# The mask of the band's second scores, opened as four products on quarters of the array

## The chip, the core and the metric

The kernel runs on one core of a Trainium2 chip. The metric is the device time of one execution in microseconds (us), the median of three runs. TensorE does the matrix products into PSUM, VectorE (DVE), ScalarE (ACT) and GpSimd (POOL) do the rest, SyncE (SP) issues most transfers. The engines run side by side, each in its own order, and meet only in semaphores.

## What is computed

Six blocks of two transformer layers, one behind the other, on 4096 tokens of 128 numbers. Layer 0 has its feed-forward block (with a full attention inside, and experts) twice and a causal attention between them; layer 1 has a routed feed-forward block twice and a band attention between them:

```python
x = L0_attn_x                                              # (16, 256, 128)
x = x + 0.5 * _L0_ffn_ref(_layernorm(x), ...)
x = x + _L0_attn_ref(_layernorm(x), ...)                   # causal, ALiBi
x = x + 0.5 * _L0_ffn_ref(_layernorm(x), ...)
x = x + 0.5 * _L1_ffn_ref(_layernorm(x), ...)
x = x + _L1_attn_ref(_layernorm(x), ...)                   # the band
x = x + 0.5 * _L1_ffn_ref(_layernorm(x), ...)
```

The change concerns the band attention alone: 16 sequences of 256 tokens, 16 heads of 8 numbers, and a query sees the keys from 32 before it to 31 behind it.

```python
scores = einsum('bhncd,bhnld->bhncl', qc, kb) / sqrt(d)
scores = where((j >= c) & (j < c + WIN), scores, -inf)     # WIN = 64
o = einsum('bhncl,bhnld->bhncd', softmax(scores), vb)
```

## The kernel before

The program is nine phases, one behind the other: full attention, experts, causal and full attention, experts, shared experts with routing, experts, band attention, experts, and the last additions. The band attention is one call of `attention_phase` (line 811). Its heads are taken in eight pairs of groups: a *unit* `u` is two heads, one in partitions 0 to 63 of the operands `c.q` and `c.k`, one in 64 to 127, so that two products of up to 64 rows stand side by side in the array.

Scores are computed twice. The *first scores* (`first`, line 1287) have the queries in the partitions; VectorE takes their row maximum (`first_maximum`, L1144). The negated maximum goes into a row of `c.q` and the *second scores* (`second`, line 1306) have the keys in the partitions, with the maximum already taken off; ScalarE takes their exponential (`exponent`, L1003), and `values` (L1340) multiplies it with the values. In the band, only 160 of 256 queries are within reach of each block of 128 keys, so a unit is 320 columns wide for each of its two heads.

What lies outside the band must get -1e30. For this a score's place in PSUM is *opened* by a product that writes the mask itself (a mask times the identity, `start=True`), and the score products add to it. `masks` (L1284) does this for the band, with one product of 128 rows by 128 and 320 columns for each of the two heads, in the first scores and in the second. The causal kind opens its second scores in another way: `quarters` (L1278) issues four products of 64 rows by 64, one for each quarter of the array. A quarter takes rows 64h to 64h + 63 of the identity and of `c.halves`, and writes 64 partitions of the place of head h; `c.halves` therefore holds each half of the mask twice, in the upper and in the lower 64 partitions.

The engines' order is written out by hand, in bodies `i` of eight steps `u` (the loop at the end of each engine's function). In step `u` TensorE issues first scores of sequence i - 2, second scores of sequence i - 3 or i - 4, and one piece of other work (values in even steps; projections, transposes and the routing's products in odd ones). There is one place in PSUM for first scores and one for second scores: `first` waits for the maximum of the unit before (`first_max`), `second` for the exponential of the unit before (`exp_done`). VectorE takes the maximum of each unit in turn and does the residual additions, normalisations and routing steps between them; `combine` (L403 to L416), about 2 us long, stands between maxima 5 and 6. The constants come by DMA in the first phase (`load_behind`, line 266), and the expert phases wait for them by their count (L1738).

Of the kernel before, what the change touches and what calls it, by code (L numbers as in the profile page):

```python
# [23 lines left out]
BF16 = mybir.dt.bfloat16  # L24
I32 = mybir.dt.int32
U16 = mybir.dt.uint16
# [4 lines left out]
P = 128  # L31
# [6 lines left out]
EXPERTS, FF = 8, 512  # L38
CHUNKS = FF // P
# [19 lines left out]
HALF = P // 2  # L59
# [16 lines left out]
MASK_AT = {"causal": (0, P), "band": (2 * P, 2 * P + 320)}  # L76
# [64 lines left out]
def allocate(nc, ctx, t):  # L141
    c = Chip()

    def sb(name, shape, dt):
        return ctx.enter_context(nc.sbuf_tensor(name, shape, dt))

    c.X = sb("X", [P, TILES, D], F32)
    c.A = sb("A", [P, TILES, D], F32)
    c.token = sb("token", [P, TILES, 2, ROW - D], I32)
    c.gates = sb("gates", [P, TILES, 2], F32)  # L150
    c.bc = sb("bc", [P, CONSTS], F32)
    c.col = sb("col", [P, 9], F32)
    c.wqkv = sb("wqkv", [P, 3, 3 * D], F32)
    c.wo = sb("wo", [P, 3, D], F32)
    c.gw = sb("gw", [P, 2, EXPERTS], F32)
    c.idf = sb("idf", [P, P], F32)
    c.idb = sb("idb", [P, P], BF16)
    c.tri = sb("tri", [P, P], BF16)
    c.ones = sb("ones", [P, P], BF16)
    c.mask = sb("mask", [P, MASKS], BF16)  # L160
    c.after = sb("after", [P, P], BF16)
    c.halves = sb("halves", [P, 2, P], BF16)
    c.mhalf = sb("mhalf", [P, 4], F32)
    c.run = sb("run", [P, EXPERTS], F32)
    c.table = sb("table", [P, 2, TILES + 72], I32)
    c.padrow = sb("padrow", [P, EXPERTS], I32)
    c.b0 = sb("b0", [P, EXPERTS * D], BF16)
    c.b0u = sb("b0u", [P, EXPERTS * P], BF16)
    c.pick = sb("pick", [P, FF], BF16)
    c.three = sb("three", [P, P], BF16)  # L170
    c.bias = sb("bias_part", [EXPERTS + 1, 3, B0], BF16)
    c.ps = ctx.enter_context(nc.psum_tensor("ps", [P, 8, 512], F32))
    c.rows = nc.dram_tensor("rows", (SLOTS, ROW), F32).ap()
    c.outs = nc.dram_tensor("outs", (OUT_ROWS, D), F32).ap()
    c.prefilled = ctx.enter_context(nc.semaphore("prefilled"))

    c.parts = nc.dram_tensor("parts", (DEEP, 2, COPIES, HD, 2, PAIRS * SEQ), BF16).ap()
    c.q = sb("q", [P, DEEP, PAIRS, SEQ], BF16)
    c.k = sb("k", [P, DEEP, PAIRS, SEQ], BF16)
    c.v = sb("v", [P, VDEEP, 2, HEADS, 32], F32)  # L180
    c.brow = sb("brow", [P, 2, D], BF16)
    c.w = sb("w", [P, (EXPERTS + 1) * W1], F32)
    c.stale = []
    c.late = ctx.enter_context(nc.semaphore("late"))
    c.biases = ctx.enter_context(nc.semaphore("biases"))
    c.weights = ctx.enter_context(nc.semaphore("weights"))
    c.shared_weights = ctx.enter_context(nc.semaphore("shared_weights"))
    return c
# [77 lines left out]
def load_behind(nc, c, t, sp, i):  # L266


    if 0 <= i < SEQS:
        piece = slice(i * W0_PIECE, (i + 1) * W0_PIECE)  # L270
        sp.dma_start(c.w[:, piece], t["w0"][:, piece]).then_inc(c.weights, 16)
    if 2 <= i < 5:
        n = i - 2
        sp.dma_start(c.b0[n:n + 1, :].rearrange("a (e n) -> a e n", e=EXPERTS),
                     c.bias[0:EXPERTS, n, FF:B0]).then_inc(c.biases, 16)
        for f in range(CHUNKS):
            at = n * CHUNKS + f
            sp.dma_start(c.b0u[at:at + 1, :].rearrange("a (e n) -> a e n", e=EXPERTS),
                         c.bias[0:EXPERTS, n, f * P:(f + 1) * P]).then_inc(c.biases, 16)
    if i == 5:  # L280
        sp.dma_start(c.after[:, :].bitcast(U16), t["after"]).then_inc(c.biases, 16)
        sp.dma_start(c.halves[:, :, :].bitcast(U16), t["halves"]).then_inc(c.biases, 16)
        sp.dma_start(c.pick[:, :].bitcast(U16), t["pick"]).then_inc(c.biases, 16)
        sp.dma_start(c.mask[:, :].bitcast(U16), t["mask"]).then_inc(c.biases, 16)
        sp.dma_start(c.rows[SPARE:SHARED, :], t["pads"][EXPERTS * P:, :]).then_inc(c.prefilled, 16)
    if i == 15:
        sp.dma_start(c.w[:, EXPERTS * W1:], t["w1"][:, EXPERTS * W1:]).then_inc(c.shared_weights, 16)
# [25 lines left out]
class Phase:  # L313
# [19 lines left out]
    def sb(self, name, shape, dt=F32):  # L333
        return self.ctx.enter_context(self.nc.sbuf_tensor(f"{name}_{self.n}{self.part}", shape, dt))
# [8 lines left out]
def spread(ap, n, at):  # L343

    return ap.unsqueeze(at).broadcast_to([*ap.shape[:at], n, *ap.shape[at:]])
# [465 lines left out]
def attention_phase(nc, c, t, n, parts):  # L811
# [5 lines left out]
    with ExitStack() as ctx:  # L817
# [20 lines left out]
        second_ps, first_ps, pv_ps = c.ps[:, 0:2, :], c.ps[:, 2:4, :], c.ps[:, 4, :]  # L838
# [430 lines left out]
        def _(pe):  # L1269
            reader = {}  # L1270

            def quarters():

                for low in range(2):
                    for h in range(2):
                        rows, to = slice(HALF * h, HALF * h + HALF), slice(HALF * low, HALF * low + HALF)
                        out = second_ps[to, h, :].rearrange("p (b q) -> p b q", b=2)[:, :, 0:P]
                        nc.tensor.matmul(out, c.idb[rows, rows], spread(c.halves[rows, low, :], 2, 1), start=True,  # L1278
                                         stop=False)

            def masks(kind, ps, at):

                for h in range(2):
                    nc.tensor.matmul(ps[:, h, 0:kind.width], c.idb[:, :], c.mask[:, at:at + kind.width], start=True,  # L1284
                                     stop=False)
# [20 lines left out]
            def second(g, u):  # L1306

                kind, r = run_of(g).kind, g % DEEP
                if u == 0:
                    pe.wait_ge(max_in.sem, max_in.after(g))  # L1310
                    if SEQS <= g < SEQS + DEEP:
                        pe.wait_ge(cleared[r].sem, cleared[r].after(0))
                if 8 * g + u > 0:
                    pe.wait_ge(exp_done.sem, exp_done.after(g, u))
                if kind.causal:
                    quarters()
                if kind.band:
                    masks(kind, second_ps, MASK_AT[kind.name][1])
                for kt, lo, count, at in kind.second_pieces:
                    for h in range(2):  # L1320
                        half = slice(HALF * h, HALF * h + SCORE_K)
                        ins = nc.tensor.matmul(second_ps[:, h, at:at + count], c.k[half, r, u, kt * P:(kt + 1) * P],  # L1322
                                               c.q[half, r, u, lo:lo + count], start=kind.full, stop=kind.full or at + count == kind.width)
                ins.then_inc(second_done.sem, 1)
# [265 lines left out]
def moe_phase(nc, c, t, n, layer, shared):  # L1590
# [8 lines left out]
    with ExitStack() as ctx:  # L1599
# [134 lines left out]
        def _(pe):  # L1734
            hidden = hid_done if layer else act_done

            pe.wait_ge(c.weights, 16 * (SEQS + layer * SEQS))
            pe.wait_ge(c.biases, 16 * (3 * (1 + CHUNKS) + 4))  # L1738
            pe.wait_ge(c.shared_weights, 16)
            expert = {b: E for b in range(shared)}  # L1740

            for i in steps:
                if alive(i + 1):
# [7 lines left out]
                    for w in range(ups):  # L1751
# [5 lines left out]
                        for f in range(CHUNKS):  # L1757
                            ins = nc.tensor.matmul(up[w][:, f * P:(f + 1) * P], weights[:, f * P:(f + 1) * P],  # L1758
                                                   xT[:, (i + 1) % 4, :], start=bool(layer),
                                                   stop=bool(layer) or f == CHUNKS - 1)  # L1760
# [7 lines left out]
                if alive(i):  # L1768
# [4 lines left out]
                    for f in range(CHUNKS):  # L1773
                        ins = nc.tensor.matmul(y_ps[i % 2], hidT[:, i % 2, f * P:(f + 1) * P],  # L1774
                                               c.w[:, bass.ds(e * stride + (ups * FF + f * D), D)], start=f == 0,
                                               stop=bool(layer) and f == CHUNKS - 1)
                    if not layer:
                        ins = nc.tensor.matmul(y_ps[i % 2], c.three[:, :], c.b0[:, bass.ds(e * D, D)],  # L1778
                                               start=False, stop=True)
# [70 lines left out]
def lay_out(inputs):  # L1850
# [5 lines left out]
    def half(x):  # L1856


        return (np.ascontiguousarray(x, np.float32).view(np.uint32) >> 16).astype(np.uint16)
# [19 lines left out]
    def down(w):  # L1879
# [4 lines left out]
                         axis=1) for w in ("w1", "w3")]  # L1884
    w1 = np.concatenate([*up, np.concatenate([down(i["L1_ffn_w2_e"]), down(i["L1_ffn_w2_s"].reshape(1, FF, D))],
                                             axis=1)], axis=2).reshape(P, -1)
    q = np.arange(P)
# [16 lines left out]
    def band(lo_q, lo_k, nq, nk):  # L1904
# [3 lines left out]
    causal = np.where(q[None, :] > q[:, None], -BIG, 0.0)  # L1908
    mask = np.concatenate([causal, causal.T, band(0, 0, P, 160), band(P, 96, P, 160),
                           band(0, 0, 160, P).T, band(96, P, 160, P).T], axis=1)  # L1910

    halves = np.stack([np.concatenate([causal.T[HALF * low:HALF * low + HALF]] * 2) for low in range(2)], axis=1)

    def thirds(x):
        x, parts = x.astype(f32), []
        for _ in range(3):
            parts.append((x.view(np.uint32) & np.uint32(0xFFFF0000)).view(f32))
            x = x - parts[-1]
        return np.stack(parts)
# [4 lines left out]
    qpos = np.zeros((2, 2, 6, PAIRS, SEQ), f32)  # L1924
# [12 lines left out]
    for n in range(3):  # L1937
# [6 lines left out]
        "token": token, "pads": pads,  # L1944
        "x": i["L0_attn_x"].reshape(-1, D), "bc": bc, "col": col, "wqkv": wqkv, "wo": wo, "gw": gw, "w0": w0, "w1": w1,
        "b0": biases, "idf": ident, "idb": half(ident),
        "pick": half(pick.reshape(P, FF)), "tri": half(q[:, None] < q[None, :]), "mask": half(mask), "after": half(causal), "halves": half(halves), "qpos": half(qpos), "kpos": half(kpos),
    }
    return {k: np.ascontiguousarray(v) for k, v in out.items()}

# [13 lines left out]
```

## Time and profile before

| | us |
|---|---|
| median of three runs | 2172.04 |
| lowest and highest of the three | 2168.77, 2173.19 |
| the profiled execution | 2172.64 |
| its span, from first to last instruction | 2170.9 |
| TensorE busy (matmuls) | 1781.5 |
| VectorE busy | 1328.1 |
| ScalarE busy | 1064.5 |
| GpSimd busy | 814.8 |

The span is what the profiler saw between the first and the last instruction; the execution takes 1.7 us more. Busy times are sums over stages that have different limits, so no share of the whole span says what bounds a stage. The band attention lies between about 1495 and 1830 us; a line of code can be found there by its tiles, and lines L1302 (products of first scores) and L1322 (of second scores) are used by all three kinds of attention, told apart by their shapes and times. A matmul's duration in a row is modelled and includes the pipeline, so rows overlap; the distance from one start to the next is the better measure of what an operation costs. An operation that is repeated stands as one row with its count, such as x2. In brackets at a row's end stands how long the engine was idle ahead of it, where that was 0.2 us or more, and whose work ended it.

### The profile page before, as it was taken

Reading aid. Unit: us, or ns where it says so; the run is one execution under the profiler, and the core shown is the slowest. Engines: PE = TensorE matmul, PEld = TensorE weight load, DVE = VectorE, ACT = ScalarE, POOL = GpSimd, SP = SyncE. Lnnn points to the kernel's source line nnn. Section 1 sums busy time; section 2 is a strip of 40 time slices with the busy share of each in tenths; the row PEclk is TensorE's granted clock in tenths of the full one; section 3 lists DMA queues with packets and bytes.
Section 4 is the critical chain, followed back from the end, with each engine's and each line's share of the span. In section 5 each row is a group of like instructions: output and inputs, shape, how many; then the busy total and the mean of one; then the engine's idle time right before and its main releaser. Section 6 shows DMA issues by size and latency. Waiting matters only on the chain. (4 is left out here: it accounts for less than half of the span.)

```text
span 2170.9 us, 53199 instructions
## 1 busy us (share of the span) xinstructions
PE 1781.5 (82%) x19230; PEld 1346.1 (62%) x19256; DVE 1328.1 (61%) x4271; ACT 1064.5 (49%) x1898; POOL 814.8 (38%) x1124
## 2 busy tenths in 40 slices
PE   2788875948999988886879969994899994999993
PEld 1354445934666545543878869993355552999993
DVE  4799863226777789985228844443588885234444
ACT  1577762414666677765336634441455542234441
POOL 4455522423232345543336723332245544003331
PEclk8799997968999999998899989996899997999997
DMA  6455421234444334430224211113444431101114
GB/s 140 104 135 132 120 60 46 63 84 96 118 108 111 103 96 115 103 97 19 61 55 123 94 51 48 50 47 89 98 121 126 126 85 46 32 24 49 49 51 130
DMA packets 215881, 184.69 MB, mean 85 GB/s; under 512 B 25393, under 2 KB 190513, under 8 KB 215610
## 3 DMA queue, kind: packets, MB, share of 16 engines
q1 hardware_dynamic: 193144, 148.56, 27.4%
q0 software_dynamic: 13184, 27.42, 3.9%
q10 hardware_dynamic: 9298, 5.31, 0.8%
q8 instruction: 160, 2.62, 0.5%
q14 instruction: 95, 0.78, 0.1%
HBM read 98.71 MB, written 84.62 MB: 84 GB/s over the span
## 5 line engine op out<-in xcount | busy, mean ns | idle before, releaser
L1003 ACT ACTIVATE prob<-ps 128x1024 f32<-128x1024 f32 (+2 forms) x512 | 455.1, 889 | 317.3 <-PE ps L1322 315.1
L1144 DVE TENSOR_REDUCE m<-ps 128x4 f32<-128x1024 f32 (+1 forms) x384 | 417.2, 1086 | 127.0 <-PE ps L1302 123.6
L1726 POOL DMA_INDIRECT outs<-y,x_in x220 | 210.6, 957 | 506.2 <-DVE y L1671 505.6
L1758 PE MATMUL ps<-xT,ws 128*128 128x128 f32 x2896 | 363.5, 277 | 4.1 <-ACT xT L1692 2.0
L1758 PEld LDWEIGHTS ps<-xT,ws 128*128 128x128 f32 x2896 | 351.6, 194 | 3.4 <-issue 1.0
L1653 DVE TENSOR_TENSOR hidT<-sg,ps 128x512 f32<-128x512 f32 x174 | 119.6, 687 | 295.3 <-ACT sg L1680 295.3
L1774 PE MATMUL ps<-w,hidT 128*128 (+1 forms) x2016 | 267.0, 276 | 1.2 <-DVE hidT L1653 1.2
L1340 PE MATMUL ps<-prob,v 128*32 128x256 f32 (+4 forms) x4608 | 250.3, 337 | 0.3
L1774 PEld LDWEIGHTS ps<-w,hidT 128*128 128x128 f32 x2016 | 245.6, 192 | 1.7 <-issue 1.6
L1302 PE MATMUL ps<-k,q 48*128 48x256 bf16 (+2 forms) x2304 | 193.7, 258 | 56.3 <-DVE m L1144 45.5
L1680 ACT ACTIVATE sg<-ps 128x512 f32<-128x512 f32 x174 | 104.0, 598 | 272.4 <-PE ps L1758 272.4
L1322 PE MATMUL ps<-q,k 55*128 55x256 bf16 (+2 forms) x2304 | 186.9, 250 | 29.8 <-DMA q<-mT 20.8
L1302 PEld LDWEIGHTS ps<-k,q 48*128 48x128 bf16 (+1 forms) x2304 | 67.9, 96 | 187.1 <-DVE m L1144 91.2
L1340 PEld LDWEIGHTS ps<-prob,v 128*32 128x32 f32 x4608 | 124.8, 110 | 63.6 <-issue 23.3
L1322 PEld LDWEIGHTS ps<-q,k 55*128 55x128 bf16 x2304 | 82.6, 96 | 106.5 <-issue 36.5
L1284 PE MATMUL ps<-mask,idb 128*128 128x320 bf16 x512 | 117.7, 313 | 26.9 <-DVE m L1144 20.9
L1671 DVE COPY y<-ps 128x128 f32<-128x128 f32 x220 | 62.9, 286 | 119.2 <-PE ps L1778 116.9
L1766 PE MATMUL ps<-idf,x_in 128*128 128x128 f32 x252 | 70.4, 280 | 60.6 <-DMA x_in<-rows 60.6
L1660 DVE COPY ws<-w 128x512 f32 x220 | 91.9, 419 | 39.0 <-issue 27.6
L1139 DVE CUSTOM_DVE_ANT_0 masked<-ps,after 128x128 bf16<-128x128 f32 x256 | 63.9, 287 | 78.9 <-PE ps L1302 78.9
L702 POOL DMA_INDIRECT rows<-rows_6a,s_idx_6a x64 | 64.0, 999 | 93.0 <-DVE gates L682 78.3
L1685 ACT ACTIVATE hidT<-ps 128x512 f32<-128x512 f32 x78 | 46.6, 598 | 98.2 <-PE ps L1758 97.0
(300 smaller groups left out, 3108.7 us busy)
## 6 DMA issues: line engine op xcount, KB each, us to landing
parts<-part SPq DMA_DIRECT2D x128, 192.0 KB
q<-parts SPq DMA_DIRECT2D x128, 192.0 KB, 3.5
k<-parts SPq DMA_DIRECT2D x128, 192.0 KB, 4.5
parts<-part SPq DMA_DIRECT2D x128, 128.0 KB
x_in<-rows SPq DMA_DIRECT2D x220, 66.0 KB, 1.9
parts<-part SPq DMA_DIRECT2D x128, 64.0 KB
w<-in_w SPq DMA_DIRECT2D x16, 384.0 KB, 3.6
w<-in_w SPq DMA_DIRECT2D x16, 256.0 KB, 5.1
```

Source lines behind the costliest of these rows:

```text
L1003: nc.scalar.activation(prob[:, unit % 4, :, 0:width], second_ps[:, :, 0:width], ACT.Exp, scale=SCALE).then_inc(exp_done.sem, 1)
L1144: ins = nc.vector.reduce_max(m[:, :, :, u], first_ps[:, :, 0:kind.first_width].rearrange("p h (t k) -> p t h k", t=2), AX)
L1284: nc.tensor.matmul(ps[:, h, 0:kind.width], c.idb[:, :], c.mask[:, at:at + kind.width], start=True, stop=False)
L1302: ins = nc.tensor.matmul(first_ps[:, h, at:at + count], c.q[half, r, u, qt * P:(qt + 1) * P], c.k[half, r, u, lo:lo + count], start=kind.f ...
L1322: ins = nc.tensor.matmul(second_ps[:, h, at:at + count], c.k[half, r, u, kt * P:(kt + 1) * P], c.q[half, r, u, lo:lo + count], start=kind. ...
L1340: ins = nc.tensor.matmul(pv_ps[32 * h:32 * h + 32, to:to + count], c.v[:, g % VDEEP, kt, 4 * j + h, :], prob[:, (2 * j + h // 2) % 4, h % ...
L1653: nc.vector.tensor_tensor(hidT[:, (i + 1) % 2, :], sg[:, (i + 1) % 2, :], up_ps[(i + 1) % 2][1], ALU.mult).then_inc(hid_done.sem, 1)
L1660: nc.vector.tensor_copy(ws[:, b % 3, w, :], up_weights(expert, w, b)).then_inc(staged[w].sem, 1)
L1680: ins = nc.scalar.activation(sg[:, (i + 1) % 2, :], up_ps[(i + 1) % 2][0], ACT.Silu)
L1726: nc.gpsimd.indirect_dma_start(out=c.outs[:, :], out_offset=bass.IndirectOffsetOnAxis(ap=x_in[:, i % TURN, D:D + 1].bitcast(I32), axis=0), ...
L1758: ins = nc.tensor.matmul(up[w][:, f * P:(f + 1) * P], weights[:, f * P:(f + 1) * P], xT[:, (i + 1) % 4, :], start=bool(layer), stop=bool(l ...
L1774: ins = nc.tensor.matmul(y_ps[i % 2], hidT[:, i % 2, f * P:(f + 1) * P], c.w[:, bass.ds(e * stride + (ups * FF + f * D), D)], start=f == 0 ...
```

## The change

The band's second scores are opened by four products of 64 rows by 64 and 320 columns, as in the causal kind, in place of two products of 128 rows by 128 and 320 columns. The mask for it is a new constant `c.sides`, made on the host from the same mask, each half of it held twice; it comes with one more transfer of 160 KB in the first phase. First scores keep `masks`.

```diff
@@ allocate
+    c.sides = sb("sides", [P, 2, 320], BF16)
@@ load_behind
         sp.dma_start(c.halves[:, :, :].bitcast(U16), t["halves"]).then_inc(c.biases, 16)
+        sp.dma_start(c.sides[:, :, :].bitcast(U16), t["sides"]).then_inc(c.biases, 16)
@@ attention_phase, TensorE
-            def quarters():
+            def quarters(kind):
                 for low in range(2):
                     for h in range(2):
                         rows, to = slice(HALF * h, HALF * h + HALF), slice(HALF * low, HALF * low + HALF)
-                        out = second_ps[to, h, :].rearrange("p (b q) -> p b q", b=2)[:, :, 0:P]
-                        nc.tensor.matmul(out, c.idb[rows, rows], spread(c.halves[rows, low, :], 2, 1), start=True,
-                                         stop=False)
+                        if kind.causal:
+                            out = second_ps[to, h, :].rearrange("p (b q) -> p b q", b=2)[:, :, 0:P]
+                            opening = spread(c.halves[rows, low, :], 2, 1)
+                        else:
+                            out, opening = second_ps[to, h, 0:kind.width], c.sides[rows, low, :]
+                        nc.tensor.matmul(out, c.idb[rows, rows], opening, start=True, stop=False)
...
-                if kind.causal:
-                    quarters()
-                if kind.band:
-                    masks(kind, second_ps, MASK_AT[kind.name][1])
+                if not kind.full:
+                    quarters(kind)
@@ moe_phase, TensorE
-            pe.wait_ge(c.biases, 16 * (3 * (1 + CHUNKS) + 4))
+            pe.wait_ge(c.biases, 16 * (3 * (1 + CHUNKS) + 5))
@@ lay_out
+    seen = mask[:, 2 * P + 320:]
+    sides = np.stack([np.concatenate([seen[HALF * low:HALF * low + HALF]] * 2) for low in range(2)], axis=1)
```

No instruction changes its place. TensorE's order around two steps of a body before (mask is the band's mask, idb the identity; the second L1284 of each pair is the opening of second scores):

```order
L1284 MATMUL ps<-mask,idb 128x320 x2
L1302 MATMUL ps<-k,q 128x160 x4
L1284 MATMUL ps<-mask,idb 128x320 x2
L1322 MATMUL ps<-q,k 128x160 x4
L1368 MATMUL ps<-brow,three 128x256
```

The same with the change, at a like place:

```order
L1289 MATMUL ps<-mask,idb 128x320 x2
L1307 MATMUL ps<-k,q 128x160 x4
L1284 MATMUL ps<-sides,idb 64x320 x4
L1325 MATMUL ps<-q,k 128x160 x4
L1425 MATMUL ps<-idf,o 128x128 x2
```

In all 128 second scores two products have become four, and nothing else of TensorE's order differs.

## Rows read from the trace of the kernel before

**Rows 1.** Busy time (x instructions) by stretch, TensorE's clock, DMA share, GB/s.

```profile
1687.63:1694.73 7.10, 7.10 (x104) 3.97 (x105) 5.39 (x25) 4.04 (x10) 2.03 (x4) 1.00 0.45 131
679.20:689.20 10.00, 9.56 (x168) 5.79 (x166) 7.52 (x34) 5.44 (x9) 3.48 (x4) 1.00 0.33 97
...
1543.00:1546.00 3.00, 3.00 (x24) 0.67 (x14) 1.38 (x4) 0.66 (x2) 1.89 (x2) 0.50 0.03 9
1650.00:1700.00 50.00, 48.31 (x642) 27.35 (x642) 42.88 (x168) 27.45 (x59) 25.45 (x33) 1.00 0.51 135
...
1795.00:1810.00 15.00, 13.23 (x231) 8.04 (x229) 8.03 (x48) 8.85 (x17) 7.92 (x10) 1.00 0.14 44
```

The columns after the stretch and its length are PE, PEld, DVE, ACT and POOL.

**Rows 2.** Timeline of TensorE, a like pass of the band: start, duration, operation.

```profile
1683.78 0.45 PE L1284 MATMUL ps<-mask,idb 128*128 128x320 bf16 x2 [0.82 <-DVE m L1144]
...
1684.40 0.45 PE L1284 MATMUL ps<-mask,idb 128*128 128x320 bf16 x2
1684.78 0.31 PE L1322 MATMUL ps<-q,k 55*128 55x160 bf16 x4
...
1687.63 0.43 PE L1284 MATMUL ps<-mask,idb 128*128 128x320 bf16 x2
...
1701.83 0.45 PE L1284 MATMUL ps<-mask,idb 128*128 128x320 bf16 x2 [0.81 <-DVE m L1144]
```

**Rows 3.** Timeline of TensorE in the causal stage.

```profile
640.28 0.28 PE L1296 MATMUL ps<-after,idb 128*128 128x128 bf16 x2
640.49 0.34 PE L1302 MATMUL ps<-k,q 54*128 54x128 bf16 x6
640.76 0.30 PE L1278 MATMUL ps<-halves,idb 64*64 64x256 bf16 x4
641.00 0.34 PE L1322 MATMUL ps<-q,k 55*128 55x128 bf16 x6
```

**Rows 4.** Page, part 5: the causal openings (busy us, mean ns, idle before).

```profile
L1278 PE MATMUL ps<-halves,idb 64*64 64x256 bf16 x512 | 39.2, 297 | 2.7 <-DMA q<-mT 2.2 <-ACT prob L1003 0.3
```

**Rows 5.** Timeline of VectorE, the same like pass (L1144 takes the maximum).

```profile
1686.67 0.81 DVE L1144 TENSOR_REDUCE m<-ps 128x4 f32<-128x640 f32 x1
...
1692.80 0.82 DVE L1144 TENSOR_REDUCE m<-ps 128x4 f32<-128x640 f32 x1 [0.48 <-PE ps L1302]
...
1694.44 0.17 DVE L611 TENSOR_TENSOR u_6a<-u_6a,bc 128x16 f32<-128x16 f32 x1
1694.73 0.83 DVE L1144 TENSOR_REDUCE m<-ps 128x4 f32<-128x640 f32 x1
...
1697.16 0.25 DVE L511 BATCH_NORM_AGGREGATE r_mv_6a<-r_stats_6a 128x2 f32<-128x6 f32 x2
1697.37 0.82 DVE L1144 TENSOR_REDUCE m<-ps 128x4 f32<-128x640 f32 x1
```

**Rows 6.** Timeline of VectorE, maximum 5 of pass 3 and maximum 6 of pass 14.

```profile
1554.56 0.83 DVE L1144 TENSOR_REDUCE m<-ps 128x4 f32<-128x640 f32 x1 [1.82 <-PE ps L1302]
...
1753.42 0.82 DVE L1144 TENSOR_REDUCE m<-ps 128x4 f32<-128x640 f32 x1 [0.22 <-PE ps L1302]
```

**Rows 7.** Timeline of TensorE, beginning of the band stage.

```profile
1533.17 0.71 PE L1284 MATMUL ps<-mask,idb 128*128 128x320 bf16 x2
1533.81 0.45 PE L1322 MATMUL ps<-q,k 55*128 55x160 bf16 x4
...
1541.05 0.45 PE L1284 MATMUL ps<-mask,idb 128*128 128x320 bf16 x2 [1.77 <-DVE m L1144]
...
1593.56 0.45 PE L1284 MATMUL ps<-mask,idb 128*128 128x320 bf16 x2 [1.00 <-DVE m L1144]
```

**Rows 8.** Timeline of TensorE, behind the last first scores.

```profile
1798.50 0.45 PE L1284 MATMUL ps<-mask,idb 128*128 128x320 bf16 x2 [0.80 <-ACT prob L1003]
```

**Rows 9.** Timeline of SyncE's issues, the first stage: last constants, next transfer.

```profile
119.65 0.62 SPq L285 DMA_DIRECT2D rows<-in_pads x1
127.47 3.01 SPq L903 DMA_DIRECT2D parts<-part  x6
```

More of the change, by code:

```diff
@@ L1946, in lay_out @@
         "b0": biases, "idf": ident, "idb": half(ident),
-        "pick": half(pick.reshape(P, FF)), "tri": half(q[:, None] < q[None, :]), "mask": half(mask), "after": half(causal), "halves": half(halves), "qpos": half(qpos), "kpos": half(kpos),
+        "pick": half(pick.reshape(P, FF)), "tri": half(q[:, None] < q[None, :]), "mask": half(mask), "after": half(causal), "halves": half(halves), "sides": half(sides), "qpos": half(qpos), "kpos": half(kpos),
     }
```

## The prediction

> **What bounds the kernel now.** I read the busy times by stretch first. The band stage is the only one whose work changes, and there the openings that the diff rewrites begin at 1533.17 us [rows 7]. Over 1650 to 1700 us TensorE is busy 48.3 of 50 us and VectorE 42.9, at a granted clock of 1.00 [rows 1]. That says only that both are close to a limit, not which one is. So next I read TensorE's timeline of one pass (a pass is the eight pairs of scores of one sequence; passes count from 1 to 16). The opening of first scores 7 waits 0.82 us for VectorE's maximum, and the same wait stands 18.05 us later with 0.81 [rows 2]. Eight passes, 6 to 13, repeat this. Last I read VectorE's timeline, for where it in turn waits. Before maximum 3 it sits 0.48 us until the products of TensorE are there, and before maximum 4 it is idle from 1694.61 (1694.44 + 0.17) to 1694.73 [rows 5].
>
> So a pass has two parts. From first opening 1 (1687.63) to maximum 4 (1694.73) TensorE is busy 7.10 of 7.10 us and VectorE 5.39 [rows 1]: TensorE sets the pace. From maximum 4 to first opening 7 (1701.83), and on through maximum 8, which ends at 1687.48 (1686.67 + 0.81) just ahead of first opening 1 at 1687.63, VectorE sets it, with one round trip through TensorE in between [rows 2, 5]. A shorter opening is worth something in the first part only.
>
> **The change, part by part.** *The price of one opening.* Now it is two products of 320 columns, 128 rows by 128; from its start to that of the score products behind it pass 0.38 us (1684.40 to 1684.78) [rows 2]. The causal stage of this trace already has openings in the new form, with 256 columns: 0.24 us (640.76 to 641.00) [rows 3]. Its four products are listed as one row of 0.30 us [rows 3], while one of them alone takes a mean of 0.297 [rows 4], so all four run at the same time, not one after another. What 64 more columns cost is not in the trace. The two-product form gives a price per column: two masks of 128 columns take 0.21 us (640.28 to 640.49), two of 320 take 0.38 [rows 2, 3], so 384 columns cost 0.17, or 0.43 ns each (0.417 by the 2.4 GHz of a granted clock of 1.00). Four at once pay 64 x 0.417 = 0.027 only once: 0.236 + 0.027 = 0.263 us, with 0.378 for the old form to the last digit. **The saving is 0.115 us.** Bounds: no price for width leaves 0.236 (saves 0.142); all of it in proportion gives 0.295 (saves 0.083). I take 0.115, since the column price is measured on the same engine and the concurrency on the same form.
>
> *Where it counts.* The kernel has 128 such openings, so 128 x 0.115 = 14.7 us of TensorE's time goes. In each of the eight like passes:
> second openings 1, 2 and 3 lie between first opening 1 and maximum 4, and count in full: 3 x 0.115 = 0.345. VectorE can follow: its idle time before maximum 4 is 0.12, and just 0.115 of it is used up by the third [rows 5].
> The fourth counts little. Maximum 5 starts at 1697.37, when the instruction ahead of it (1697.16 + 0.25) is only ending [rows 5]: VectorE has no more than some 0.04 to give.
> Openings 5 to 8, and the rest of 4, lie beside VectorE's work and lengthen the wait of first opening 7: by its time TensorE is 6 x 0.115 = 0.69 ahead and VectorE 0.385, so the wait grows from 0.82 to about 1.1 us. These 4 openings cost and gain nothing.
> A pass gets shorter by 0.385 us: 8 x 0.385 = 3.1 us.
>
> The other passes, read the same way. In passes 3 to 5 VectorE still waits for TensorE before maximum 5 (1.82 us in pass 3 [rows 6], less in the two behind it), so the fourth opening counts too: 12 x 0.115 = 1.4. In pass 14 the additions that feed the next sequences have ended, VectorE waits 0.22 before maximum 6 [rows 6], and five openings count; in passes 15 and 16 four do: 13 x 0.115 = 1.5. Behind the last first scores there is only the loop opening, products, exponential, next opening: TensorE waits for ScalarE each time (0.80 us before one of them) [rows 8], so all 13 openings that are left count: 1.5. In pass 2 the second scores begin at half clock, where an opening takes 0.64 us (1533.17 to 1533.81) [rows 7]; three openings count, two of them cold. A cold one would save 0.25, but if the clock comes back at its own time, half is lost again: 0.35 together.
>
> *What is added.* One transfer of 160 KB of constants, once, in the first stage. SyncE issues its neighbours there until 120.27 (119.65 + 0.62) and then nothing until 127.47 [rows 9]; an issue like the 0.62 of its neighbour fits in these 7.2 us: nothing. Without that cover it would cost that once. One more count in a semaphore's wait, of transfers long landed: nothing. TensorE gets two products and two weight loads more per opening; no engine waits in a new place, and nothing else moves.
>
> **Sum:** 3.1 + 1.4 + 1.5 + 1.5 + 0.35 = 7.85 us. From the profiled execution's 2172.64 (its span 2170.9 and 1.7 around it) that leaves 2164.8; the median of the runs shown lies 0.6 lower, so 2164.2. With 62 openings counting in full, the bounds of the price give 5.7 us (2166.3) and 9.6 us (2162.4).
>
> **The rivals.** *No gain, because TensorE's instructions are not fed faster.* In its bound stretch TensorE takes 104 products in 7.10 us, one per 0.068; after the change it would be 110 in 6.71, one per 0.061 [rows 1]. If the supply is at its limit, two more products per opening take what the shorter columns give, and the time stays at 2171 to 2172. Against it: the causal stage sustains 168 in 10.00 us, one per 0.060, with openings of this form [rows 1]. It is barely faster, so this is open. The Trainium skill ("TensorE: Matmul & The Clock Gate", section "Wait — 56ns, not 53.3ns?") puts the sequencer's microcode at about 62 ns per matmul when hardware decode is off. By that rule, as an estimate, the two added matmuls cost 0.124 us per opening, more than is saved, and the sum would be about zero; the 0.060 of the causal stage lies slightly under it and so speaks against it.
>
> *All openings count.* If VectorE's limit is softer than I read it (its waits filled by other work), up to 14.7 us go: 2157.3. Against it stands the 0.82 us that TensorE already waits in each like pass [rows 2].
>
> *Slower: the clock.* The longer wait at first opening 7 is the place. After a wait of 1.77 us at 1541.05 the granted clock was 0.50 from 1543 to 1546 [rows 1, 7], where products and opening take 0.64 + 0.38 in place of 0.38 + 0.24, 1.65 times as long. Each us at half clock costs about 0.4. Some 2.5 us of it in every like pass (8 x 2.5 x 0.4 = 8) eat the gain; from there on the kernel is slower. With 6 us per pass it loses 19 and ends at 2183. Against it: a wait of 1.00 us in pass 5 (1593.56) had no such drop, and at 88% busy (13.23 of 15 us) the clock stayed at 1.00 [rows 1, 7]; my wait of 1.1 us is close to the former.
>
> *The opening runs in two pairs, not four at once.* Then 256 columns would need 2 x 0.107 for the columns and hardly anything for the switch; the causal row leaves no room for that, and I fold this into no gain.
>
> **How the numbers follow.** Forecast 0.72, no or little gain 0.15, all openings 0.05, clock 0.08. A measurement of this kernel can tell about 0.2% (4.3 us), so faster means under 2167.7: the forecast with its lower bound lies there but for a rest (0.70 of 0.72), with all openings 0.75. Same: 0.18, from no gain, the rest, and a clock case that only eats the gain. Slower: 0.07. The range goes from 2160.5, a little past the upper price, to 2171.0, which takes in the forecast and half of the no-gain case; about 0.2 is left out.
>
> **What would show it.** Right: openings of second scores to their products 0.26 us and not 0.38; eight like passes of 17.66 us in place of 18.05; the wait at first opening 7 at 1.1 us; VectorE's idle time before maximum 4 nearly gone. The openings' price is wrong if they take 0.30 or more; the supply rival shows as gaps inside the products behind them; the clock rival as a granted clock under 1.00 between 1560 and 1800. If passes shrink by 0.9 us, VectorE never bound them.

## The result and the profile after

| | before | after |
|---|---|---|
| median of twenty runs, us | 2173.15 | 2163.88 |
| lowest and highest | 2168.77, 2184.64 | 2158.45, 2171.93 |
| the profiled execution | 2172.64 | 2168.63 |
| its span | 2170.9 | 2166.8 |

The ratio is 0.9955, with a 95% interval from 0.9943 to 0.9967: between 7.2 and 12.4 us less. The two profiled executions are only 4.1 us of span apart, because code that the change does not touch ran longer ahead of the band in the second one: first opening 1 of pass 1 stands at 1507.04 us before and at 1510.45 after (in two more executions of the changed kernel, below, at 1509.17 and 1505.89). From that opening to the last second scores the band takes 301.09 us before and 294.16 after, 6.9 less.

TensorE's busy time over the whole program falls by 6.7 us, from 1781.5 to 1774.8. That mixes the band with phases whose work is the same and whose sums vary from one execution to the next. The costliest groups by line over 1500 to 1810 us (busy, mean ns of one, idle before) show the openings alone, in the kernel before:

```profile
L1284 PE MATMUL ps<-mask,idb 128*128 128x320 bf16 x512 | 117.7, 313 | 26.9 <-DVE m L1144 20.9 <-DMA k<-parts 3.3 <-ACT prob L1003 2.1
```

and in the changed kernel:

```profile
L1289 PE MATMUL ps<-mask,idb 128*128 128x320 bf16 x256 | 60.5, 321 | 28.9 <-DVE m L1146 25.7 <-DMA k<-parts 3.2
...
L1284 PE MATMUL ps<-sides,idb 64*64 64x320 bf16 x512 | 42.9, 325 | 2.3 <-ACT prob L1005 1.8
```

117.7 us have become 103.4 (60.5 + 42.9): of the 14.7 us of TensorE's work that were to go, 14.3 are gone. Half of it, 6.9 us, left the band's time. Where the other half stayed is read from the timelines.

TensorE's timeline of the changed kernel, in a like pass (first openings 1, 2, 5, 7 and the next 1; one second opening with its products):

```profile
1688.16 0.43 PE L1289 MATMUL ps<-mask,idb 128*128 128x320 bf16 x2 [0.17 <-DVE m L1146]
...
1688.77 0.33 PE L1284 MATMUL ps<-sides,idb 64*64 64x320 bf16 x4
1689.03 0.31 PE L1325 MATMUL ps<-q,k 55*128 55x160 bf16 x4
...
1690.03 0.45 PE L1289 MATMUL ps<-mask,idb 128*128 128x320 bf16 x2
...
1696.71 0.44 PE L1289 MATMUL ps<-mask,idb 128*128 128x320 bf16 x2
...
1701.88 0.45 PE L1289 MATMUL ps<-mask,idb 128*128 128x320 bf16 x2 [0.98 <-DVE m L1146]
...
1705.73 0.43 PE L1289 MATMUL ps<-mask,idb 128*128 128x320 bf16 x2 [0.17 <-DVE m L1146]
```

Three things are to be seen, against [rows 2]. A second opening now takes 0.26 us to its products (1688.77 to 1689.03), where it took 0.38; its four products stand as one row of 0.33 us where one of them takes 0.325 on the mean, so they run at once and not in two pairs. The pass takes 17.57 us (1688.16 to 1705.73), where it took 18.05. And first opening 7 waits 0.98 us, where it waited 0.82; a new wait of 0.17 stands at first opening 1, which came straight after its neighbour before.

VectorE's timeline of the changed kernel, same pass (maxima 3, 4, 5, the instruction ahead of 4, and two between 4 and 5):

```profile
1693.10 0.82 DVE L1146 TENSOR_REDUCE m<-ps 128x4 f32<-128x640 f32 x1 [0.37 <-PE ps L1307]
...
1694.74 0.18 DVE L613 TENSOR_TENSOR u_6a<-u_6a,bc 128x16 f32<-128x16 f32 x1
1694.91 0.83 DVE L1146 TENSOR_REDUCE m<-ps 128x4 f32<-128x640 f32 x1
...
1696.67 0.17 DVE L613 TENSOR_TENSOR u_6a<-u_6a,bc 128x16 f32<-128x16 f32 x1
1696.77 0.48 DVE L504 BATCH_NORM_STATS2 r_stats_6a<-X 128x6 f32<-128x128 f32 x2
...
1697.44 0.81 DVE L1146 TENSOR_REDUCE m<-ps 128x4 f32<-128x640 f32 x1
```

Beside [rows 5], the idle time ahead of maximum 4 is gone (1694.74 + 0.18 is past 1694.91), and the one ahead of maximum 3 is down from 0.48 to 0.37.

First opening 5 of the kernel before, on TensorE's timeline:

```profile
1696.65 0.43 PE L1284 MATMUL ps<-mask,idb 128*128 128x320 bf16 x2
```

Counted from first opening 1 of the pass, the two timelines read so:

| us behind first opening 1 | before | after | less |
|---|---|---|---|
| first opening 2 | 1.99 | 1.87 | 0.12 |
| first opening 3 | 4.45 | 4.21 | 0.24 |
| first opening 4 | 6.37 | 6.01 | 0.36 |
| first opening 5 | 9.02 | 8.55 | 0.48 |
| maximum 5 | 9.74 | 9.28 | 0.47 |
| first opening 7 | 14.20 | 13.72 | 0.48 |
| next first opening 1 | 18.04 | 17.57 | 0.48 |

The gain grows by about one whole opening at a time, four times, and then by nothing. By this count four openings of eight are worth something, where the prediction had three and a third; what lies behind the fourth is told further down.

Busy time of the changed kernel by stretch (columns as in [rows 1]):

```profile
1688.16:1694.91 6.75, 6.75 (x113) 3.97 (x113) 5.38 (x25) 3.80 (x9) 1.79 (x4) 1.00 0.45 131
1546.00:1552.80 6.80, 6.58 (x76) 2.56 (x64) 2.87 (x8) 2.64 (x6) 2.15 (x2) 0.50 0.39 117
1560.00:1800.00 240.00, 223.36 (x3420) 132.23 (x3419) 201.99 (x767) 132.02 (x270) 114.14 (x147) 1.00 0.41 113
```

In the stretch that TensorE bounds, 113 products go through in 6.75 us, one per 0.060, without a gap. Over 1560 to 1800 us the granted clock stays at 1.00. The middle line belongs to the head of the band and comes back below.

### The profile page after: what moved, and what is told of

The parts are those of the page before. It is cut to its first block and busy times, and to the rows that moved or that the text cites. A ratio compares the mean times of both kernels' runs of the same rounds, so it can differ in the third digit from the quotient of the medians.

```text
span 2166.8 us, 53738 instructions
## 1 busy us (share of the span) xinstructions
PE 1774.8 (82%) x19512; PEld 1349.4 (62%) x19512; DVE 1326.6 (61%) x4271; ACT 1063.8 (49%) x1898; POOL 813.4 (38%) x1124
## 3 DMA queue, kind: packets, MB, share of 16 engines
q8 instruction: 162, 2.65, 0.5%
## 5 line engine op out<-in xcount | busy, mean ns | idle before, releaser
L1703 ACT ACTIVATE ws<-w 128x512 f32 x142 | 89.7, 632 | 4.8 <-issue 4.8
```

The costliest lines, as they stand in the source:

```text
L1703: nc.scalar.activation(ws[:, b % 3, 0, :], up_weights(expert, 0, b), ACT.Copy).then_inc(staged[0].sem, 1)
```

## The experiments

Single executions of either kernel scatter by some 15 us, so a kernel that ran once is read by its pass and its waits, not by its time. In each kernel the pass is taken as the distance between like first openings of neighbouring passes.

**Which openings count.** Three kernels with part of the change alone. The edit in each is one condition; here the first, with units 5 to 7 (second openings 1 to 3); the others have `(0,)` (opening 4) and `(1, 2, 3, 4)` (openings 5 to 8).

```diff
-                if not kind.full:
+                if kind.causal or (kind.band and u in (5, 6, 7)):
                     quarters(kind)
+                elif kind.band:
+                    masks(kind, second_ps, MASK_AT[kind.name][1])
```

Openings 1 to 3:

> Only the second openings 1 to 3 of a pass (units 5 to 7) are in quarters, the others as before. If these lie on the part that TensorE bounds, a like pass gets shorter by 3 x 0.115: from 18.05 to 17.70 us. If the gain of the full change (0.47 per pass) came evenly from its eight openings, this gives 3/8 of it: 17.87.

Opening 4:

> Only second opening 4 of a pass (unit 0) is in quarters. The prediction gave it 0.04 us: a like pass of 18.01. If it counts in full, as the pass of 17.57 with the full change suggests, 17.93.

Openings 5 to 8:

> Only the second openings 5 to 8 of a pass (units 1 to 4) are in quarters. If they lie beside VectorE's work, a like pass stays at 18.05 us and the wait at first opening 7 grows from 0.82 by two openings (5 and 6) to 1.05. If the gain is spread evenly over the eight, a pass takes 17.81; if all eight counted in full, 17.59.

TensorE's timelines, first opening 7 of neighbouring passes (in the last kernel with first opening 1 between them). Openings 1 to 3 alone:

```profile
1661.14 0.45 PE L1289 MATMUL ps<-mask,idb 128*128 128x320 bf16 x2 [0.82 <-DVE m L1146]
...
1678.83 0.45 PE L1289 MATMUL ps<-mask,idb 128*128 128x320 bf16 x2 [0.81 <-DVE m L1146]
```

Opening 4 alone:

```profile
1669.52 0.45 PE L1289 MATMUL ps<-mask,idb 128*128 128x320 bf16 x2 [0.85 <-DVE m L1146]
...
1687.48 0.45 PE L1289 MATMUL ps<-mask,idb 128*128 128x320 bf16 x2 [0.85 <-DVE m L1146]
```

Openings 5 to 8 alone:

```profile
1664.40 0.45 PE L1289 MATMUL ps<-mask,idb 128*128 128x320 bf16 x2 [0.98 <-DVE m L1146]
...
1668.25 0.43 PE L1289 MATMUL ps<-mask,idb 128*128 128x320 bf16 x2 [0.17 <-DVE m L1146]
...
1682.44 0.45 PE L1289 MATMUL ps<-mask,idb 128*128 128x320 bf16 x2 [0.98 <-DVE m L1146]
```

The passes are 17.69, 17.96 and 18.04 us, against 18.05 before. So openings 1 to 3 bring 0.355 and leave the wait at opening 7 alone; opening 4 brings 0.08; openings 5 to 8 bring nothing and make both waits of the changed kernel, 0.98 (1.05 was expected) and 0.17. That settles which openings count in a like pass. The three parts add up to 0.435, the change brings 0.475: alone, opening 4 gives a little less than it does behind the other three (it lies between the 18.01 and the 17.93 that were expected, and the reason is shown below). The times, one run each, were 2164.50, 2174.92 and 2169.41.

**Do more products cost?** The changed kernel with four further products of 32 columns in each opening.

```diff
-                for low in range(2):
-                    for h in range(2):
+                for n, low, h in [(n, low, h) for n in range(1 + kind.band) for low in range(2) for h in range(2)]:
+                    if True:
...
-                            out, opening = second_ps[to, h, 0:kind.width], c.sides[rows, low, :]
-                        nc.tensor.matmul(out, c.idb[rows, rows], opening, start=True, stop=False)
+                            cols = 32 if n else kind.width
+                            out, opening = second_ps[to, h, 0:cols], c.sides[rows, low, 0:cols]
+                        nc.tensor.matmul(out, c.idb[rows, rows], opening, start=n == 0, stop=False)
```

> The changed kernel, with four more quarter products of only 32 columns behind each opening's four (they add the mask to itself there, so what is hidden stays hidden). If the number of TensorE's instructions has no price of its own, an opening takes 0.26 plus about 0.02 to 0.04 us, and a like pass 17.6 to 17.75. If TensorE cannot be fed faster than a product per 0.06 us, an opening takes 0.25 more and a like pass 18.5.

TensorE's timeline of that kernel, one second opening and its products:

```profile
1671.31 0.35 PE L1285 MATMUL ps<-sides,idb 64*64 64x320 bf16 x8
1671.59 0.31 PE L1326 MATMUL ps<-q,k 55*128 55x160 bf16 x4
```

Eight products take 0.28 us where four take 0.26, and the pass is 17.63 us against 17.57 (its one execution took 2170.61). Four more products cost 0.02 us, about what 32 more columns cost at 0.417 ns each (0.013). The rival of the instruction supply is refuted: at 0.06 us per product the opening would have grown by 0.24. The Trainium skill ("TensorE: Matmul & The Clock Gate", section "Wait — 56ns, not 53.3ns?") puts the sequencer's microcode at about 62 ns per matmul with hardware decode off; by that rule, as an estimate, the eight would take 0.50 us. The trace has 0.28, so that bound is not the one at work here.

**Is it VectorE that bounds the rest?** The band's maximum reads every second key only, 320 of 640 columns, once in the kernel before and once in the changed one.

```diff
-    ... first_ps[:, :, 0:kind.first_width].rearrange("p h (t k) -> p t h k", t=2), AX)
+    ... first_ps[:, :, 0:kind.first_width].rearrange("p h (t k) -> p t h k", t=2)
+        [:, :, :, 0:kind.first_width // 2:2 if kind.band else 1], AX)
```

The kernel before with it:

> The kernel before, but VectorE takes the band's maximum over every second key only (320 of 640 columns read; any such maximum gives the same softmax as long as no exponential overflows, so only VectorE's time is changed). A maximum should take about 0.5 us in place of 0.83, 2.6 us less per pass for VectorE, so TensorE bounds the whole pass: its waits of 0.82 and about 0.18 us go, and a like pass takes some 17.05 us. This is the base for the next kernel.

The changed kernel with it:

> The changed kernel with the same lighter maximum. If openings 5 to 8 are worth nothing only because VectorE bounds that part, then now all eight count: 8 x 0.115 = 0.92 us less than the kernel with masks and the light maximum, about 16.1 us per like pass, and about 14 us less over the whole kernel. If they are worth nothing for another reason, the difference stays at the 0.47 us per pass of the full change and at 8 to 9 us in all.

TensorE's timeline of the kernel before with the shorter maximum, a first opening and the same one of the next pass:

```profile
1641.95 0.43 PE L1285 MATMUL ps<-mask,idb 128*128 128x320 bf16 x2
...
1659.15 0.43 PE L1285 MATMUL ps<-mask,idb 128*128 128x320 bf16 x2
```

The pass is 17.20 us, 0.85 shorter than with the whole maximum (17.05 was expected; TensorE still waits 0.15 us at first opening 7), and 2155.20 us stand against 2173.91 before (ratio 0.9932, from 0.9909 to 0.9955). With nothing of TensorE's work changed, VectorE's work alone shortens the pass: its stretches do bound part of it. TensorE's timeline of the changed kernel with the shorter maximum, first opening 7 of three passes, and second opening 4 between them:

```profile
1646.05 0.45 PE L1290 MATMUL ps<-mask,idb 128*128 128x320 bf16 x2 [0.32 <-DVE m L1146]
...
1656.60 0.33 PE L1285 MATMUL ps<-sides,idb 64*64 64x320 bf16 x4 [0.30 <-DMA q<-mT]
...
1663.03 0.45 PE L1290 MATMUL ps<-mask,idb 128*128 128x320 bf16 x2 [0.32 <-DVE m L1146]
...
1673.75 0.33 PE L1285 MATMUL ps<-sides,idb 64*64 64x320 bf16 x4 [0.49 <-DMA q<-mT]
...
1680.18 0.45 PE L1290 MATMUL ps<-mask,idb 128*128 128x320 bf16 x2 [0.32 <-DVE m L1146]
```

Most passes take 16.60 us, so the change brings 0.60 under a lighter VectorE, where it brings 0.475 under the whole one. The time is 2145.60 (ratio to before 0.9892, from 0.9858 to 0.9927), 9.6 us under the kernel with the shorter maximum alone. The direction is as expected, the size is not: 16.1 us were expected. Opening 7 still waits 0.32 us for VectorE, and in some passes a wait that neither kernel has comes in: second opening 4 waits for the transfer that puts the maxima into `c.q` (0.30 and 0.49), and these passes take 16.98 and 17.15.

**One step further.** First scores opened in quarters as well.

```diff
-    c.sides = sb("sides", [P, 2, 320], BF16)
+    c.sides = sb("sides", [P, 2, 2, 320], BF16)
...
-                    masks(kind, first_ps, MASK_AT[kind.name][0])
+                    quarters(kind, first_ps)
```

> The openings of the first scores are in quarters too (a second constant of 160 KB). First openings stand on VectorE's path as well, since products and maximum follow them: in a like pass openings 1 to 4, and the one of unit 7 behind the wait, shorten it, the others lie beside VectorE's work. 5 x 0.115 = 0.58 us less than the full change's 17.57: 17.0 us; over 16 passes some 9 us less again, 2155 where the change gives 2164. If TensorE could not be fed faster (two more products per opening again), the pass stays at 17.5 or more and the time near 2163.

TensorE's timeline of that kernel (first opening 7, and later a second opening 2 with the products ahead of it):

```profile
1675.78 0.33 PE L1285 MATMUL ps<-sides,idb 64*64 64x320 bf16 x4 [1.00 <-DVE m L1146]
...
1681.54 0.31 PE L1308 MATMUL ps<-k,q 48*128 48x160 bf16 x4
1681.96 0.33 PE L1285 MATMUL ps<-sides,idb 64*64 64x320 bf16 x4
...
1692.98 0.33 PE L1285 MATMUL ps<-sides,idb 64*64 64x320 bf16 x4 [1.00 <-DVE m L1146]
```

Its waits over 1560 to 1760 us (total us, times, longest):

```profile
PEld ps L1285 <- ACT prob L1005: 3.6, 12, 0.3
```

The pass is 17.20 us and not 17.0. From the products of first scores to second opening 2 pass 0.42 us, where in other steps of the pass it is 0.24: the place in PSUM is not free, since ScalarE's exponential of the unit before is still running. A third engine has become the bound at that point. The time was 2158.00 against 2170.30 (ratio 0.9951, from 0.9936 to 0.9967), as far from before as the change itself. So both were timed again beside each other on one chip.

> The changed kernel, timed beside the version that opens both scores in quarters on the same chip. 2163 to 2165 us.

> Both scores opened in quarters, timed beside the changed kernel. Its like pass took 17.21 us where the change has 17.57; with some 14 passes that is 5 us less than the change: 2158 to 2160 us. If the rest of the kernel gives it back, no difference to the change.

They gave 2163.03 and 2160.48 against 2171.48: ratios 0.9959 (from 0.9943 to 0.9975) and 0.9958 (from 0.9941 to 0.9976). The change repeats; the further step cannot be told from it in the whole time, though in the profiles its band is 3.2 us shorter (291.09 against 294.30). Its profile shows something that takes part of the gain back. Busy time near the end of the band, both scores in quarters:

```profile
1772.60:1775.90 3.30, 3.30 (x26) 2.19 (x25) 1.63 (x5) 0.70 (x1) 0.87 (x2) 0.50 0.15 44
1786.30:1789.50 3.20, 3.20 (x43) 1.78 (x40) 1.11 (x7) 1.87 (x4) 1.42 (x4) 0.50 0.15 46
```

The changed kernel, as timed again, in the first of these stretches (in the second its clock is 1.00 too):

```profile
1772.60:1775.90 3.30, 3.23 (x57) 1.66 (x55) 3.02 (x16) 0.85 (x3) 1.90 (x2) 1.00 0.08 25
```

In 6.5 us the granted clock was 0.50, the lower of the two levels, where the changed kernel kept 1.00. From first opening 7 of pass 15 to that of pass 16 it took 17.09 us, the changed kernel 15.94.

**Both scores in quarters, with the shorter maximum.**

> Both scores opened in quarters and VectorE's maximum over every second key. With quarters for second scores alone the light maximum gave passes of 16.60 us, at times 16.97 where the transfer of the maxima came late. First openings add their 0.115 where TensorE bounds: some 0.4 us, 16.2 us per pass, if the transfer and ScalarE let it; 2140 us in all. If the late transfer becomes the rule, passes stay at 16.6 to 17.0 and the time at 2145.

Four passes took 16.23 us, the others 16.75 to 17.05; 2148.61 us in all (ratio 0.9914, from 0.9889 to 0.9939). The first figure is what was expected with nothing in the way; the longer passes are of the kind that the transfer of the maxima makes above. As a whole it is not ahead of the kernel with one score in quarters and the same maximum.

**The change once more,** to see which of its stretches repeat.

> The changed kernel once more, unaltered. Like passes of 17.57 us again. If the longer stretch at half clock in the second pass (6.9 us in the changed kernel's profile, 3.4 in the one before) belongs to the change, it is there again; if it varies by the execution, it may be either.

The pass is 17.57 again and the band 294.23 us; one run, 2167.22. The head of the band differs; that is told at the end.

## Why the prediction came out as it did

*The price of an opening* held: 0.263 us is also the median of the 128 in the trace, where 0.378 stood, so the estimate from a price per column and four at once (a saving of 0.115) needs no correction. Worked out with 0.417 ns per column, 0.130 of the new opening is fixed (0.263 - 320 x 0.417 ns) and 0.111 of the old one (0.378 - 640 x 0.417 ns). What the change saves is columns; it pays nearly the same fixed part.

*The like passes*: the step that failed is the fourth opening, put at 0.04 of its 0.115. It counts whole, about 0.12. From maximum 4 to maximum 5 VectorE took 2.64 us before and takes 2.53 now. About 0.05 of the difference is the room that the prediction saw there. The other 0.06 is an instruction of VectorE's own that got quicker. VectorE's timeline of the kernel before:

```profile
1696.49 0.23 DVE L611 TENSOR_TENSOR u_6a<-u_6a,bc 128x16 f32<-128x16 f32 x1
1696.65 0.47 DVE L502 BATCH_NORM_STATS2 r_stats_6a<-X 128x6 f32<-128x128 f32 x2
```

The next instruction began 0.16 us behind it; in the changed kernel (second timeline above, 1696.67 and 1696.77) it begins 0.10 behind. Before, GpSimd began an indirect transfer at 1696.52, just beside it; in the changed kernel its neighbours begin at 1695.68 and 1696.94, and the instruction lies between them. Two of the kernels above tell the shares apart. The same instruction with openings 1 to 3 alone:

```profile
1673.50 0.17 DVE L613 TENSOR_TENSOR u_6a<-u_6a,bc 128x16 f32<-128x16 f32 x1
```

and with opening 4 alone:

```profile
1682.23 0.24 DVE L613 TENSOR_TENSOR u_6a<-u_6a,bc 128x16 f32<-128x16 f32 x1
```

With openings 1 to 3 alone the transfer begins 0.26 us behind the instruction (1673.76), which is quick; the step from maximum 4 to 5 is still 2.65 us (1671.73 to 1674.38), now with VectorE idle for 0.02 at its end, as TensorE bounds it. With opening 4 alone the transfer begins 0.03 behind (1682.26), the instruction is as slow as before, and the step is 2.59 us (1680.47 to 1683.06): the 0.05 alone. So openings 1 to 3 move VectorE against GpSimd, and opening 4 can use the 0.06 that this frees. That the neighbouring transfer is what made the instruction slow fits all four kernels, but is argued: none moved the transfer by itself. The row that the prediction took as VectorE's firm limit held 0.06 us that went with the phase between the engines. A pass gained 0.475 in place of 0.385, the eight 3.8 us in place of 3.1.

*The wait at first opening 7* grew to 0.98, not to 1.1. TensorE's lead was to grow by 0.69 us against VectorE's 0.385. With VectorE 0.475 ahead it should be some 0.09 less, which gives 1.03. The rest is a wait that the prediction did not have: behind opening 6, the transposes of `oT` (L1413, in the changed kernel L1416) began 0.24 us behind the products ahead of them before (1699.57 to 1699.81) and begin 0.31 behind now (1699.39 to 1699.70), as they wait for ScalarE's copy `oT` (over 1560 to 1760 us twelve such waits, 2.3 us in all; before, none is listed). The statement that openings 5 to 8 are worth nothing in a like pass was shown by itself.

*Passes 14 to 16 and the end*: passes 14 and 15 gained 0.62 and 0.47, near the 0.58 and 0.46 forecast. Pass 16 and all behind it gained 1.54 us, not 1.96. Here the failed term is "all 13 openings that are left count". There are 12. From one second opening to the next the eleven steps sum to 17.34 us before and 16.49 after: 0.85 less. Seven steps gained 0.10 to 0.12 each, four only 0.07 together. One of these four, all engines, the kernel before:

```profile
1799.99 0.45 PE L1284 MATMUL ps<-mask,idb 128*128 128x320 bf16 x2
...
1800.61 1.09 PE L1413 MATMUL ps<-idf,oT 128*128 128x128 f32 x8
...
1800.72 0.70 ACT L1003 ACTIVATE prob<-ps 128x640 f32<-128x640 f32 x1
...
1801.67 0.43 PE L1284 MATMUL ps<-mask,idb 128*128 128x320 bf16 x2
```

The same in the changed kernel:

```profile
1796.90 0.33 PE L1284 MATMUL ps<-sides,idb 64*64 64x320 bf16 x4
...
1797.50 0.86 PEld L1416 LDWEIGHTS ps<-idf,oT 128*128 128x128 f32 x8 [0.23 <-ACT oT L1013]
1797.50 1.09 PE L1416 MATMUL ps<-idf,oT 128*128 128x128 f32 x8
1797.52 0.70 ACT L1005 ACTIVATE prob<-ps 128x640 f32<-128x640 f32 x1
...
1798.63 0.33 PE L1284 MATMUL ps<-sides,idb 64*64 64x320 bf16 x4
```

The exponential begins 0.62 us behind the opening and not 0.73, so the opening's gain is there; but the next opening stands behind other products of TensorE (L1416 and five small ones). These wait 0.23 us for ScalarE's copy `oT` and begin 0.60 us behind the opening, where it was 0.62, and the step is 1.73 us where it was 1.68. The chain of opening, products and exponential is not the only one in this stretch; the prediction took the step with the 0.80 us wait [rows 8] for all of them.

*The head of the band*: passes 2 to 5 gained 0.51 us in the profiled execution, not 1.75. The changed kernel's execution had 6.8 us at the lower clock there (second line of its stretches), the one before 3.4. Beside the kernel with openings 5 to 8 alone, whose execution had a like stretch at half clock, passes 2 to 5 are 1.5 us shorter (70.80 against 72.33; two more executions of the changed kernel took 70.86 and 70.85). The term for pass 2 alone stays open: the half clock lay elsewhere than in the trace before.

*What is added*: the new transfer cost nothing that shows, as forecast. Its issue takes 0.43 us, and the next one behind the constants goes out at 127.41 us, where it was 127.47 [rows 9].

*The sum*: 1.5 (passes 2 to 5, at a like clock), 3.8, 1.1 and 1.5 make 7.9 us, against 7.85; with the 0.51 us that the two profiled executions have for passes 2 to 5 it is 6.9. That the first of these meets the forecast to within 0.1 is luck: the like passes gave 0.7 more, the end some 0.4 and the head some 0.25 less. The whole program's 9.3 us between medians is somewhat more; 7.9 lies in its interval of 7.2 to 12.4, and no run here can attribute the rest. That the forecast time, 2164.2, is so near the 2163.88 is luck as well: it starts from the three runs' median, 1.1 us below that of twenty. The bounds of the price, 5.7 and 9.6 us in the prediction, are 5.9 and 9.5 with the 62 openings that it names; nothing rests on them.

*The rivals*: no gain for want of instruction supply is refuted by the eight products in 0.28 us and by 113 in 6.75. All openings counting is refuted by openings 5 to 8 alone, with 18.04. Two pairs one behind the other would need 640 columns, 0.267 us at 0.417 ns each; the whole opening takes 0.263. The clock did not cost the change its gain: 1.00 from 1560 to 1800 us, with a wait of 0.98. It was a sound rival all the same, one step on: with both scores in quarters the clock falls near the end.

## What to carry to other kernels

Where two engines take turns in bounding a loop, count a shortened operation by its place: only in the stretch where its engine bounds does it count, and a kernel that changes the other places alone shows that directly. Treat a stretch that another engine bounds as firm only if its own instructions ran at their usual length in the row you read. At a loop's end, follow each step's last wait: one step with a clear wait does not stand for its neighbours.

## What was not expected of the hardware

The stretch at half clock in the head of the band differs from execution to execution of the same kernel, with the same instructions ahead of it. The changed kernel had it from 35.5 to 42.3 us behind first opening 1 of pass 1 (second line of its stretches). The same place in its second profile, with half of it at the lower clock, busy times by stretch:

```profile
1544.70:1551.50 6.80, 6.29 (x98) 2.97 (x96) 3.62 (x9) 2.67 (x6) 3.06 (x3) 0.78 0.36 108
```

The kernel with openings 5 to 8 alone, at about that place:

```profile
1540.00:1546.70 6.70, 6.47 (x78) 2.68 (x70) 2.88 (x8) 2.68 (x6) 2.44 (x3) 0.51 0.40 120
```

The kernel before had half clock for the first 3.4 us of it (to 1546.00, [rows 1]), and then:

```profile
1546.00:1549.40 3.40, 3.40 (x52) 1.73 (x52) 2.16 (x4) 2.04 (x6) 0.00 (x0) 1.00 0.75 225
```

The changed kernel's pass 2 took 18.82 us the first time and 20.59 the second, pass 3 17.79 and then 16.08. A single pass of one profile's head is therefore no evidence of a difference of a us, while the like passes, at full clock, repeated to 0.01 us.

A small one: four products on the four quarters cost nearly nothing beside four others there. Eight in 0.28 us are 0.035 each, below the 0.060 that the engine kept up over 113 products of mixed shapes.
